# Running the two state-space layers of a small network as one stage with one semaphore set

## The diff under test

The two calls of the stage become one, over 64 rows in place of twice 32, with one set of semaphores and buffers and the row's layer chosen by its number. The weights of both layers are loaded at the start, into arrays of their own; the input and convolution weights are staged in scan buffers that are free then. Squares of a row of layer 1 wait until layer 0 has finished that row. At the start ScalarE, VectorE and TensorE wait for the weights later than before, and VectorE prepares the weights of both layers. The three tables of places hold other numbers. The loop over a layer's middle rows is written once for each layer, as before.

```diff
-MAMBA_VECTOR = {"gate_output": 2, "residual": 4, "sum_squares": 10, "rounding_loss": 12}
-MAMBA_SCALAR = {"stage_gate": 7, "activate": 9, "high_part": 13, "normalise": 19, "middle_part": 15, "squares": 10,
-                "softplus0": 22, "low_part": 17, "softplus1": 23, "softplus_exp": 23, "softplus_one": 25,
-                "softplus_log": 25, "copy_xT": 29, "stage_u0": 31, "stage_u1": 31}
-MAMBA_TENSOR = {"output": 1, "project_ssm": 2, "take_high": 3, "project_dt0": 3, "take_middle": 3, "project_dt1": 6,
-                "skip": 6, "transpose": 11, "project_u0": 11, "project_u1": 11, "project_gate": 15}
+MAMBA_VECTOR = {"gate_output": 2, "residual": 3, "sum_squares": 2, "rounding_loss": 11}
+MAMBA_SCALAR = {"stage_gate": 8, "activate": 8, "high_part": 12, "normalise": 4, "middle_part": 13, "squares": 1,
+                "softplus0": 17, "low_part": 17, "softplus1": 18, "softplus_exp": 20, "softplus_one": 24,
+                "softplus_log": 24, "copy_xT": 27, "stage_u0": 31, "stage_u1": 31}
+MAMBA_TENSOR = {"output": 1, "project_ssm": 1, "take_high": 2, "project_dt0": 3, "take_middle": 3, "project_dt1": 5,
+                "skip": 7, "transpose": 10, "project_u0": 11, "project_u1": 11, "project_gate": 15}
...
-def mamba_stage(net, X, layer):
+def mamba_stage(net, X):
...
-    L = layer
+    LAYERS = t["m_A_log"].shape[0]
+    R_ALL = LAYERS * B
...
-        w_norm = sb("w_norm", [P, 1])
+        w_norm = [sb(f"w_norm{l}", [P, 1]) for l in range(LAYERS)]
+        w_u = [sb(f"w_u{l}", [P, 2, NC * P]) for l in range(LAYERS)]
...
-        w_conv = hs[RING - 1][:, :, 0:NC * P]
+        w_conv = [hs[RING - 1 - 2 * l][:, :, 0:NC * P] for l in range(LAYERS)]
+        w_in = [hs[RING - 2 - 2 * l][:, 0, :] for l in range(LAYERS)]
...
+        def layer_of(r):
+            return r // B if isinstance(r, int) else looping[0]
+
+        def x_row(r):
+            return X[:, bass.ds(r - layer_of(r) * B, 1)].rearrange("p a t d -> p (a t) d")
+
         def rows(eng, first, body):
+            def single(r):
+                body(r, r % 2, r > 0, r + 1 < R_ALL, r + 2 < R_ALL, r + 3 < R_ALL)
+
             first()
-            body(0, 0, False, True, True, True)
-            with eng.Fori(0, B // 2 - 2) as i:
-                for k in range(2):
-                    body(i * 2 + (k + 1), 1 - k, True, True, True, True)
-            body(B - 3, 1, True, True, True, False)
-            body(B - 2, 0, True, True, False, False)
-            body(B - 1, 1, True, False, False, False)
+            for l in range(LAYERS):
+                single(l * B)
+                looping[0] = l
+                with eng.Fori(0, B // 2 - 2) as i:
+                    for k in range(2):
+                        body(i * 2 + (l * B + k + 1), 1 - k, True, True, True, True)
+                for r in range(l * B + B - 3, l * B + B):
+                    single(r)
...
+            for l in range(LAYERS):
+                sp.dma_start(decay[:, l], t["m_A_log"][l]).then_inc(decay_ready, 16)
+            for l in range(LAYERS):
+                load_weights(l)
...
-            act.wait_ge(decay_ready, 16)
-            nc.scalar.activation(decay[:], decay[:], ACT.Exp).then_inc(decay_ready, 1)
-            act.wait_ge(decay_ready, 17)
-            nc.scalar.mul(decay[:], decay[:], -1.0).then_inc(decay_ready, 1)
-            act.wait_ge(decay_ready, 18)
-            act.wait_ge(loaded, 16 * LOADS)
             act.wait_ge(pads, 2)
-            def row(r):
-                return X[:, bass.ds(r, 1)].rearrange("p a t d -> p (a t) d")
+            def make_decay():
+                act.wait_ge(decay_ready, 16 * LAYERS)
+                nc.scalar.activation(decay[:], decay[:], ACT.Exp).then_inc(decay_ready, 1)
+                act.wait_ge(decay_ready, 16 * LAYERS + 1)
+                nc.scalar.mul(decay[:], decay[:], -1.0).then_inc(decay_ready, 1)
+                act.wait_ge(decay_ready, 16 * LAYERS + 2)
...
+                if layer_of(r):
+
+                    wait_all(act, act_passed, (x_done, r - (B - 1)))
+                nc.scalar.activation(sq[:], x_row(r), ACT.Square).then_inc(sq_ready, 1)
...
                 squares(2)
+                make_decay()
+                for l in range(LAYERS):
+                    act.wait_ge(loaded[l], 16 * LOADS)
                 copy_xT(0)
...
-            dve.wait_ge(loaded, 16 * LOADS)
...
+            def prepare(l):
+                dve.wait_ge(loaded[l], 16 * LOADS)
+                st.then(nc.vector.tensor_scalar(w_in[l], w_in[l], w_norm[l][:, 0:1], None, ALU.mult))
+                st.then(nc.vector.tensor_tensor(w_u[l][:], w_conv[l], w_in[l][:, 0:NC * P].unsqueeze(1).to_broadcast([P, 2, NC * P]),
+                                                ALU.mult))
+                st.then(nc.vector.tensor_copy(w_g[l][0:D], w_in[l][0:D, NC * P:(NC + 1) * P]))
+                st.then(nc.vector.tensor_copy(w_g[l][D:2 * D], w_in[l][D:2 * D, (NC + 1) * P:2 * NC * P]))
+                for c in range(NC):
+                    st.then(nc.vector.tensor_scalar(w_skip[l][:, c, :], net.ident[:], skip[l][:, c:c + 1], None, ALU.mult))
+                dve.sem_inc(weights_ready, 1)
...
-                for r in range(3):
+                for r in range(2):
                     sum_squares(r)
+                prepare(0)
+                sum_squares(2)
+                for l in range(1, LAYERS):
+                    prepare(l)
                 rounding_loss(0)
...
-            pe.wait_ge(weights_ready, 1)
-            pe.wait_ge(loaded, 16 * LOADS)
+            pe.wait_ge(pads, 2)
...
                 transpose(0)
+                pe.wait_ge(weights_ready, 1)
+                pe.wait_ge(loaded[0], 16 * LOADS)
...
                 c_row(0, 0, BY_VECTOR[0])
+                pe.wait_ge(weights_ready, LAYERS)
+                for l in range(1, LAYERS):
+                    pe.wait_ge(loaded[l], 16 * LOADS)
...
-        for layer in range(2):
-            mamba_stage(net, net.H, layer)
-            net.clear_semaphores()
+        mamba_stage(net, net.H)
+        net.clear_semaphores()
```

More of the change, by code:

```diff
@@ L432, in mamba_stage @@
     place = {n: j for j, n in enumerate(states_in_order(NS))}
-    L = layer
+    LAYERS = t["m_A_log"].shape[0]
+    R_ALL = LAYERS * B
     with ExitStack() as ctx:
         def sb(name, shape, dt=F32):
-            return ctx.enter_context(nc.sbuf_tensor(f"m{L}_{name}", shape, dt))
+            return ctx.enter_context(nc.sbuf_tensor(f"m_{name}", shape, dt))
         def sem(name):
-            return net.semaphore(ctx, f"m{L}_{name}")
+            return net.semaphore(ctx, f"m_{name}")
         def bank(name, *shape):
-            return ctx.enter_context(nc.psum_tensor(f"m{L}_{name}", [P, *shape], F32))
-        w_in = sb("w_in", [P, 2 * NC * P])
-        w_norm = sb("w_norm", [P, 1])
[L446 to L455, removed]
+            return ctx.enter_context(nc.psum_tensor(f"m_{name}", [P, *shape], F32))
+        w_norm = [sb(f"w_norm{l}", [P, 1]) for l in range(LAYERS)]
+        w_u = [sb(f"w_u{l}", [P, 2, NC * P]) for l in range(LAYERS)]
+        w_g = [sb(f"w_g{l}", [P, P]) for l in range(LAYERS)]
+        conv_b = [sb(f"conv_b{l}", [P, NC]) for l in range(LAYERS)]
+        w_x = [sb(f"w_x{l}", [P, NC, P]) for l in range(LAYERS)]
+        w_dt = [sb(f"w_dt{l}", [P, NC * P]) for l in range(LAYERS)]
+        dt_b = [sb(f"dt_b{l}", [P, NC]) for l in range(LAYERS)]
+        decay = sb("decay", [P, LAYERS, NC, NS])
+        skip = [sb(f"skip{l}", [P, NC]) for l in range(LAYERS)]
+        w_skip = [sb(f"w_skip{l}", [P, NC, P]) for l in range(LAYERS)]
+        w_out = [sb(f"w_out{l}", [P, NC, D]) for l in range(LAYERS)]
         pick = sb("pick", [DT0, NS, P], BF16)
@@ L478, in mamba_stage @@
         Cs = sb("Cs", [P, NP, S])
-        c_rows = [nc.dram_tensor(f"m{L}_c_rows{k}", [NP, S], F32) for k in range(2)]
-        b_rows = [nc.dram_tensor(f"m{L}_b_rows{k}", [NS, S], F32) for k in range(2)]
+        c_rows = [nc.dram_tensor(f"m_c_rows{k}", [NP, S], F32) for k in range(2)]
+        b_rows = [nc.dram_tensor(f"m_b_rows{k}", [NS, S], F32) for k in range(2)]
         dBu = [sb(f"dBu{k}", [P, NC, S]) for k in range(RING)]
         hs = [sb(f"hs{k}", [P, NC, S]) for k in range(RING)]
-        w_conv = hs[RING - 1][:, :, 0:NC * P]
+        w_conv = [hs[RING - 1 - 2 * l][:, :, 0:NC * P] for l in range(LAYERS)]
+        w_in = [hs[RING - 2 - 2 * l][:, 0, :] for l in range(LAYERS)]
         hC = [sb(f"hC{k}", [P, NC, S]) for k in range(2)]
@@ L491, in mamba_stage @@
         dA = bank("dA", SLOTS, S)
-        loaded, pads, w_step, weights_ready = sem("loaded"), sem("pads"), sem("w_step"), sem("weights_ready")
+        loaded = [sem(f"loaded{l}") for l in range(LAYERS)]
+        pads, w_step, weights_ready = sem("pads"), sem("w_step"), sem("weights_ready")
         decay_ready = sem("decay_ready")
@@ L510, in mamba_stage @@
         block = ctx.enter_context(nc.Block())
+        looping = [0]
+        def layer_of(r):
```

(79 more changed lines are left out.)

## The computation

```python
h = layer_norm(x, pre_g, pre_b)
for i in range(2):
    h = h + mamba_mixer(rms_norm(h, norm_w[i]), inproj_w[i], conv_w[i], conv_b[i], xproj_w[i],
                        dtproj_w[i], dtproj_b[i], A_log[i], D_param[i], outproj_w[i])
# mamba_mixer: project to u and gate; causal convolution of 4 and silu on u; project u to dt_r, B, C;
# dt = softplus(dt_r @ dtproj + b); then for each of N = 16 states of 256 channels
#   h_t = exp(dt * A) * h_(t-1) + dt * u * B_t ;  y_t = sum over states of h_t * C_t  + u * D
# y * silu(gate), projected back to 64 features
```

## Where the time went without the edit

| | before |
|---|---|
| median of 3 runs | 5821.57 us (5817.5 to 5829.03) |
| profiled execution: own time, span | 5816.18 us, 5814.4 us |
| busy, share of the span | PE 4936.8 us (85%), DVE 4616.2 us (79%), POOL 3875.5 us (67%), ACT 3645.8 us (63%) |
| busy from 600 to 1000 us (inside layer 0) | DVE 390.13 us, POOL 384.16 us, PE 350.37 us, ACT 296.40 us |
| busy from 2010 to 2060 us (between the layers) | DVE 5.75 us, POOL 0.00 us, PE 20.08 us, ACT 26.19 us |

### Its profile

One profiled execution on the slowest core, in us unless ns is written; L12 is line 12 of the kernel. 1 busy time (PEld: TensorE's weight loads), 2 busy tenths in 40 slices (PEclk: granted clock), 3 DMA queues, 4 the chain that ended last, 5 costly groups with the idle time before them and its releaser, 6 DMA issues. The chain is left out here.

```text
span 5814.4 us, 79081 instructions
## 1 busy us (share of the span) xinstructions
PE 4936.8 (85%) x18188; PEld 2225.6 (38%) x18188; DVE 4616.2 (79%) x6613; ACT 3645.8 (63%) x5802; POOL 3875.5 (67%) x2223
## 2 busy tenths in 40 slices
PE   4488888888988678888888888869999777699999
PEld 4233333333333223333333333324444344344443
DVE  7499999999999779999999999965555355555654
ACT  3577777777777477777777777635545466444443
POOL 5599999999999679999999999932222011022222
PEclk7699999999999889999999999989999899899999
DMA  8133323322333223233233223300000000000000
GB/s 227 51 97 95 103 93 96 103 94 96 100 95 98 65 87 102 91 94 102 94 95 103 93 95 100 98 30 5 6 5 5 1 0 0 12 6 5 6 5 7
DMA packets 226191, 386.80 MB, mean 67 GB/s; under 512 B 45592, under 2 KB 50521, under 8 KB 226102
## 3 DMA queue, kind: packets, MB, share of 16 engines
q1 hardware_dynamic: 226102, 385.76, 21.4%
HBM read 374.64 MB, written 11.01 MB: 66 GB/s over the span
## 5 line engine op out<-in xcount | busy, mean ns | idle before, releaser
L872 DVE TENSOR_TENSOR_SCAN m_hs<-m_dA,m_dBu 128x512 f32<-128x512 f32 x2048 | 2367.3, 1206 | 85.3 <-POOL m_dBu L612 54.6
L612 POOL TENSOR_TENSOR m_dBu<-m_dtu,m_Bs 128x1024 f32<-128x1024 f32 x1024 | 2382.3, 2358 | 24.7 <-POOL m_dtu L604 24.2
L754 ACT ACTIVATE m_dA<-m_dt,m_decay 128x512 f32<-128x512 f32 x2048 | 1366.9, 686 | 724.4 <-DVE m_hs L872 723.3
L1008 PE MATMUL m_Y<-m_hC,ident 128*128 128x512 f32 x3072 | 1522.9, 619 | 46.1 <-DVE m_yg L889 46.1
L881 DVE TENSOR_TENSOR m_hC<-m_hs,m_Cb 128x1024 f32<-128x1024 f32 x768 | 920.0, 1198 | 18.3 <-PE m_Cb L994 15.1
L1397 ACT ACTIVATE f_hid<-f_h_ps 128x1024 f32<-128x1024 f32 x512 | 525.1, 1026 | 647.3 <-PE f_h_ps L1726 638.7
L1008 PEld LDWEIGHTS m_Y<-m_hC,ident 128*128 128x128 f32 x3072 | 601.3, 198 | 539.3 <-issue 448.6
L1726 PE MATMUL f_h_ps<-f_xc,f_w1s 64*128 64x512 f32 x2048 | 668.0, 687 | 0.1
L622 POOL TENSOR_TENSOR m_hC_pool<-m_hs,m_Cs 128x1024 f32<-128x1024 f32 x256 | 604.5, 2361 | 30.2 <-PE m_Y L1015 30.2
L1589 DVE TENSOR_TENSOR f_xc<-f_xT,f_c_ps 128x512 f32<-128x512 f32 x384 | 263.6, 686 | 405.3 <-PE f_c_ps L1717 377.2
L994 PE MATMUL m_Cb<-m_parts,m_pick 96*128 96x512 bf16 x768 | 305.2, 397 | 287.5 <-DVE m_hC L881 286.9
(11 more groups left out here) (258 smaller groups left out, 6849.8 us busy)
## 6 DMA issues: line engine op xcount, KB each, us to landing
m_Bs<-m_b_rows SPq DMA_DIRECT2D x1024, 256.0 KB, 3.2
m_Cs<-m_c_rows SPq DMA_DIRECT2D x256, 256.0 KB, 3.4
ids<-in_id_syscall SPq DMA_DIRECT2D x16, 512.0 KB
ids<-in_id_opcode SPq DMA_DIRECT2D x16, 512.0 KB
ids<-in_id_event SPq DMA_DIRECT2D x16, 256.0 KB
ids<-in_id_fault SPq DMA_DIRECT2D x16, 256.0 KB
ids<-in_id_transition SPq DMA_DIRECT2D x16, 256.0 KB
kept_h<-h SPq DMA_DIRECT2D x16, 256.0 KB, 6.9
```

Of the source, the lines that this page charges most:

```text
L612: nc.gpsimd.tensor_tensor(dBu[n % RING][:], dtu[:], Bs[n % LOADED][:].unsqueeze(1).to_broadcast([P, NC, S]), ALU.mult).then_inc(dbu_ready, 1)
L754: nc.scalar.activation(dA[:, i % SLOTS, :], dt[k][:, c, :], ACT.Exp, scale=decay[:, c, n:n + 1]).then_inc(da_ready, 1)
L872: nc.vector.tensor_tensor_scan(hs[n % RING][:, c, :], dA[:, i % SLOTS, :], dBu[n % RING][:, c, :], 0.0, ALU.mult, ALU.add).then_inc(scan_d ...
L1008: last = nc.tensor.matmul(Y[:, c, :], net.ident[:], hC[place[n] % 2][:, c, :], start=(n == BY_VECTOR[0]), stop=False)
```

## Expected

VectorE was taken to set the pace in the two state-space layers, about 54.3 us a row. Gains of about 75 us (gap), 8 us (first start) and 12 us (moved slots) summed to 95 us: 5727 us, range 5693 to 5755 us.

## On the chip

New time over old: 0.9729, so faster.

The kernel after takes 5661.94 us (5659.48 to 5664.45, 4 runs), the kernel before beside it 5819.53 us: a ratio of 0.9729 (95% interval 0.9714 to 0.9744), 157.6 us faster. The profiled execution has a span of 5659.5 us, 154.9 us less than before.

A forecast was written before the change was run, and what follows sets the result against it.

The forecast's parts named there:

- The merge: Between the two state-space layers and at the first start: joining the layers gains about 75 us and 8 us, together about 83 us.
- the drain and refill between the two layers: VectorE's gap from layer 0's last queued product (1990.8 us) to layer 1's first scan (2071.5 us): net gain about 75 us.
- the earlier first start: At the stage's start squares no longer wait for weights until 198.0 us; the chain to the first copy starts some 8 us earlier.
- The moved places: Moved slots in all 64 rows, with rounding one state earlier: counted as 0.2 us a row, 12 us in all.
- The bound of 1.3 us: VectorE's idle time in a row: only about 1.3 us a row to give.
- the 0.2 us: Gain counted per row for the moved slots, with rounding one state earlier: 12 us in all.
- The two waits: In 1200 us VectorE waits 16.9 us for GpSimd's input products, GpSimd 23.5 us for VectorE's rounding; VectorE's waits called small.
- The way to the other side: TensorE's earlier projection, queued behind an unfinished activation, holds back C rows: 1.6 us a row, 102 us; chance of slower 0.03.

## Looking back

### Why the prediction was wrong: half the gain was a loop that it took for two small waits

The kernel after is 157.6 us faster; 95 us were forecast. The forecast had two parts.

**The merge: right.** It said that the drain and refill between the two layers are worth about 75 us and the earlier first start about 8 us, 83 us together. The traces show 74.7 us and 7.7 us, and with the merge alone, the places as before, the kernel took 5734.57 us, 83.0 us less than before.

**The moved places: wrong in size.** It said that the rounding one state earlier would remove GpSimd's wait of 1.1 us a row, but that VectorE has only about 1.3 us of idle a row to give; it counted 0.2 us a row, 12 us in all. Measured, between the merge alone and the kernel after, it is 72.6 us, and the row went from 54.30 to 53.19 us. The bound of 1.3 us was right; the step that failed is the 0.2 us, a term that no row supported. The row became 1.11 us shorter, most of what VectorE had to give. The two waits, VectorE's 16.9 us for GpSimd's products and GpSimd's 23.5 us for VectorE's rounding (from 600 to 1800 us), were taken as two small losses of two engines that are each nearly full. They are two ends of one loop, and the loop set the row.

The loop can be read off the kernel before. VectorE's timeline (start us, us, instruction, [idle <-releaser]): the rounding step's result that GpSimd waits for, the correction `m_ex`, ends at 1060.27 + 0.68 = 1060.95 us, the scan of state 2 of the next row waits 1.19 us for GpSimd's third input product (`m_dBu`), and the next correction ends at 1115.23 us.
```profile
1060.27 0.68 DVE L854 SCALAR_TENSOR_TENSOR m_ex<-m_W,m_ex 128x512 f32<-128x512 f32 x1
...
1077.29 2.34 DVE L872 TENSOR_TENSOR_SCAN m_hs<-m_dA,m_dBu 128x512 f32<-128x512 f32 x2 [1.19 <-POOL m_dBu L612]
...
1114.55 0.68 DVE L854 SCALAR_TENSOR_TENSOR m_ex<-m_W,m_ex 128x512 f32<-128x512 f32 x1
```

GpSimd's timeline in the same stretch: it waits for that correction, goes through five instructions and a product that isn't needed yet (`m_hC_pool`, state 12), and the third `m_dBu` ends about 1074.70 + 2.33 = 1077.0 us.
```profile
1061.03 1.27 POOL L589 TENSOR_TENSOR m_pos<-m_pos,m_ex 128x512 f32<-128x512 f32 x1 [0.56 <-DVE m_ex L854]
1062.48 2.35 POOL L598 TENSOR_TENSOR m_dt<-m_pos,m_log_ex 128x1024 f32<-128x1024 f32 x1 [0.17 <-POOL m_pos L589]
1064.91 2.36 POOL L604 TENSOR_TENSOR m_dtu<-m_dt,m_ug 128x1024 f32<-128x1024 f32 x1
1067.77 4.67 POOL L612 TENSOR_TENSOR m_dBu<-m_dtu,m_Bs 128x1024 f32<-128x1024 f32 x2 [0.50 <-POOL m_dtu L604]
1072.39 2.36 POOL L622 TENSOR_TENSOR m_hC_pool<-m_hs,m_Cs 128x1024 f32<-128x1024 f32 x1
1074.70 9.29 POOL L612 TENSOR_TENSOR m_dBu<-m_dtu,m_Bs 128x1024 f32<-128x1024 f32 x4
```

So once round is 16.3 us on GpSimd's leg (1060.95 to 1077.29) and 37.9 us on VectorE's (1077.29 to 1115.23), 54.3 us. From one correction to the next it has to be the row's time; that it is a loop shows in the waits at both of its ends, GpSimd's for the correction in 21 of 22 rows and VectorE's at the scan of state 2 in each of them. VectorE would have reached that scan 1.19 us sooner by itself. With the rounding one state earlier VectorE has one more scan pair and product (about 3.4 us) to do during GpSimd's leg, and the wait is gone.

The list of waits hides a part of this. In the kernel before it has VectorE wait 16.9 us for GpSimd's products and 6.6 us for ScalarE's decays, but the seven waits of the second kind stand at the same scan, in the rows where the first kind is missing. There too the third product ends just before the scan: GpSimd starts it at 1020.27 us, it ends at about 1022.6 us, and the scan starts at 1022.85 us. So the loop's wait at VectorE is 16.9 + 6.6 = 23.5 us in 22 rows, 1.07 us a row.
```profile
DVE m_hs L872 <- ACT m_dA L754: 6.6, 7, 1.0
```
```profile
1022.85 2.34 DVE L872 TENSOR_TENSOR_SCAN m_hs<-m_dA,m_dBu 128x512 f32<-128x512 f32 x2 [0.94 <-ACT m_dA L754]
```

**Main cause, shown.** The part of the gain that the forecast missed is this loop, taken apart: in the places 72.6 us in place of 12. In the merged kernel with all old places, one number alone (`POOL_LAG` 6 in place of 5) put GpSimd's product of state 12 behind the third input product (and its other three products one state later). That shortens GpSimd's leg by one operation of 2.35 us, moves no place on the other engines, and took the kernel from 5734.57 to 5650.30 us, with rows of 53.00 us. So relieving the loop alone gives all that the new tables give. The waits that were put down to ScalarE were the loop's own; those for TensorE's C rows, 5.7 us from 600 to 1800 us in the merge alone, went to 0.3 us without a place of their own, and why they went stays open. With the rounding alone put back to its old place in the kernel after, both waits of the loop returned and it took 5788.67 us, with rows of 55.20 us; a part of that is another stall, 0.7 us a row for ScalarE.

The rows agree with this. Take VectorE's waits from 600 to 1800 us away from the time of a row, and 52.9 to 53.1 us are left in each of the six kernels: 54.31 us with waits of 1.26 us before, 53.19 with 0.23 after, 53.00 with 0.01 where only GpSimd's order changed. What a change in the places is worth is what it does to VectorE's waits.

**TensorE's clock isn't the cause.** Its granted clock from 600 to 1000 us was on average 0.98 of full speed before and 1.00 after. But in the merged kernel with only the rounding and the chain of steps that leads to it moved, it was granted at 0.99 there, and the rows took 55.06 us.

**What else the other moved places do.** They keep the earlier rounding from making new stalls. With the chain moved but residual, squares, sums, normalise, transpose, skip and copy left at their places, the loop was gone and yet the kernel took 5785.35 us, 50.8 us more than the merge alone: VectorE then waited 26.1 us for ScalarE's decays and 20.7 us for TensorE's C rows in 1200 us. Which of those places is needed most wasn't tried, nor were the new places together with GpSimd's new order.

**The way to the other side: not seen.** The forecast said that the earlier projection on TensorE might hold back the C rows by 1.6 us a row. In the kernel after, VectorE doesn't wait for C rows from 600 to 1800 us; its only wait there is 5.1 us for the output projection. A stall of that kind did come, 0.95 us a row, where only the chain was moved: there the C row stood behind a projection that waited for ScalarE's late copy.

### What to carry to other kernels

When two engines are each 96 to 98% busy and each waits a little for the other, follow the waits round before pricing them one by one: from the result that B waits for, through B's queue, to the operation of A that waits for B, and back. If both ends wait in nearly every period, the loop is the bound, and what counts is what stands in the queue on it without being needed there; moving one such operation of 2.35 us was worth 84 us here. Sort the waits by the place where they stand and not only by the engine they are put down to. A move of a step in such a schedule must be tried with the places around it, since half of a set that works together can be slower than none.

### What the runs showed of the hardware that I had not expected

ScalarE's change of activation table makes a block that the other engines have to be kept busy through. ScalarE's timeline of the kernel after: a table load, the activation and a load back hold the decays up for 4.5 us. VectorE doesn't wait behind it in this kernel; with only the chain to the rounding moved, the same block lay from 1033.70 to 1038.21 us, and VectorE waited 0.96 us behind it.
```profile
1008.89 1.08 ACT L714 ACTIVATE m_raw<-m_W 128x512 f32<-128x512 f32 x2 [0.63 <-PE m_W L981]
1010.00 1.28 ACT L721 ACT_TABLE_LOAD   x1
1011.29 1.91 ACT L721 ACTIVATE m_ug<-m_raw 128x2048 f32<-128x2048 f32 x1
1013.22 1.28 ACT L774 ACT_TABLE_LOAD   x1
```

One load takes 1.28 us and starts 0.03 us after the instruction before it has ended (1008.89 + 1.08 = 1009.97 us). The Trainium skill's page "ScalarE: Activation LUTs" (section "What ACT_TABLE_LOAD costs") gives 1283 ns for the load, with which the trace agrees, and about 1380 ns of drain on top for each switch, which this trace doesn't show: the activation starts 0.01 us after the load has ended (1010.00 + 1.28 = 1011.28 us). By this trace a switch costs 1.3 us.
